# Seven half-row buffers, a single key tile in quarters, and a re-cut projection in a two-branch attention kernel

## The chip, the cores and the metric

The kernel runs on one core of a Trainium2 chip. The metric is the device time of one execution, in microseconds (us). The engines are PE (matrix product), ACT (ScalarE), DVE (VectorE), POOL (GpSimd) and SP, which only issues DMAs. They run their own instruction streams in order and wait for each other by semaphores.

## What is computed

The input is 4096 rows of 256 numbers. They are normalised (layer norm) and go through two branches whose results are added to the input. Branch 1, cut to what matters:

```python
def _yat_dense(x, w, b, alpha):
    dot = x @ w
    dist = sum(x*x, -1) + sum(w*w, 0) - 2.0*dot
    return (dot*dot / (dist + EPS) + b) * scale(alpha)
q, k, v = three such products, 16 heads of 16
attn = q @ k.T                       # per head, 4096 x 4096
sq = attn * attn
w = sq / (|q|^2 + |k|^2 - 2.0*sq + EPS)   # nsum is taken per query row
out = softmax(w) @ v ; out @ wo + bo
```

In the code the sum of norms is one number for a row of queries and a head. Branch 2 is a block of two layers over windows of 128 rows: q, k, v products with 8 heads of 64, l2-normalised q and k, rotary factors, softmax over this window and the one before it, an output product, layer norm, a gated two-matrix layer with gelu. It makes 2 x 32 = 64 windows.

## The kernel before

**Three phases.** `*_project` makes q, k, v of branch 1 and stores them in DRAM; `*_attend` does the attention over all heads, with branch 2 (`*_ffn`) woven in; `*_finish` adds up. The middle phase takes nearly all of the time.

**Projection.** First v for 32 row tiles (`dve_project` lines 287 to 298, POOL 222 to 234), then 32 blocks of 128 x 512 (`BLOCKS`: 8 groups of rows, q and k, two column halves). For a block PE makes the dot product (line 455), ACT the square and the base of the distance (377, 381), DVE the distance, its reciprocal, the quotient and bias with scale (320, 323, 330, 332), ACT the high bf16 part (408) and the square for the norm (389), POOL the rest and the low part (248, 242), ACT the middle part (394). A number is kept as three bf16 parts. The parts go to DRAM in eight stripes of 16 rows for each head (`Q_PARTS`, `K_PARTS`; line 201, one DMA for a stripe), so that one bf16 product with 128 contraction rows gives the scores at near f32 precision. Buffers of a block are double.

**Attention.** A tile of 128 queries against 4096 keys is a row of 8 pieces of 512. There are 16 x 32 = 512 rows, so 4096 pieces. All engines walk through the same list of steps, a step for a piece (`STEPS`), each with its own offset. At step st PE makes the scores of piece st + `SCORES` (line 631), transposes piece st - `TURN` (four products with the identity, 645, plus one that subtracts the row's maximum, 649), and, at every second step, weighs the values with two pieces (`WEIGH`, 660). ACT at the same step takes the exponential of the transposed piece (716) and squares the new scores into the `weights` tile (699). Scores and transposed pieces, one small product for each row (`ROW`, line 639) and the folded output (`FOLD`, 667) take turns in three PSUM banks (`NROT`): `SLOT` numbers the uses, and a use waits until the use three places before it was emptied by ACT. The weight of a key is rewritten as a constant over a denominator, pole minus 1.5 times the square. The denominators of a half row (2048 keys) are made in place: POOL does the first three pieces (line 843, 128 x 1536), ACT the fourth (`denominators`, line 707). POOL multiplies halves to pairs, quads and octs (849, 851, 855), DVE inverts the octs (758), multiplies back (765, 775), and the operation of line 785 gives the weights and their running maximum. `split_top` hands the maximum to PE. The `weights` tiles are `NW` = 3 full rows, thus six half rows; a piece is squared 14 steps ahead and transposed 10 steps behind, so 24 pieces are alive.

**Loads.** Keys of a head are one tile of 128 x 4096 bf16 in two buffers, loaded with the values at the head's row 3 of the head before (`load_head`); queries are one DMA for a row (line 594), four buffers.

**Branch 2.** Each engine's generator (`pe_ffn`, `act_ffn`, ...) is asked for one slot at the end of each step; 64 slots make a period of one window. The constants `PE_...`, `ACT_...`, `DVE_...`, `POOL_...` say in which slot a piece of work is done (line 891 on). `tops` (DVE, 1399) takes row maxima, scales them by -rinv (1412), `exponentials` (ACT, 1293) uses them as bias and rinv as scale. `rotate_q` and `rotate_k` (POOL) apply the rotary factors; only keys are multiplied by rinv before.

```python
    def bank(use):
        q = SLOT[use]
        if q >= NROT:
            pe.wait_ge(s["emptied"], q - NROT + 1)
        return t["rot"][q % NROT]
```

Of the kernel before, what the change touches and what calls it, by code (L numbers as in the profile page):

```python
# [23 lines left out]
Q_PARTS = (0, 0, 1, 1, 0, 2, 1, 2)  # L24
K_PARTS = (0, 1, 0, 1, 2, 0, 2, 1)
# [109 lines left out]
PARTS_STORED = 16 * NB  # L135


def project_tensors(nc, ctx):
    def sb(name, shape, dt=F32):
# [7 lines left out]
         "sel": sb("head_select", [P, P // DH]), "wcol": sb("w_norm_cols", [P, 2 * DC]),  # L147
# [14 lines left out]
PROJECT_SEMS = """weights xn_stored values_stored parts0_stored parts1_stored  # L162
    stats agg var normed power w_sums bv_scaled v_den v_dist v_inv den inv y0 y nsum norms_kept
    w_squares x_norm xT v_sq x_sq dot_sq dist_base high mid y_sq
    w_sums_ps x_turned v_dot dot x_sums norm_ps
    sel rstd unit v_ones v_y0 v_scaled v_done rest0 low"""


def sp_project(sp, dram, t, s, xload):
# [18 lines left out]
    part_order = {"q": Q_PARTS, "k": K_PARTS}  # L188
    sp.wait_ge(s["v_done"], T)
    sp.wait_ge(s["v_ones"], 1)  # L190
    for k in range(NBLK + 1):
# [4 lines left out]
        if k:  # L196
            g, i, n, c = BLOCKS[k - 1]
            b = (k - 1) % 2
            sp.wait_ge(s["low"], k)
            for blk, part in enumerate(part_order[n]):  # L200
                sp.dma_start(dram[n + "stack"][c * HPC:(c + 1) * HPC, blk * DH:(blk + 1) * DH, g * G:(g + 1) * G],
                             t["parts"][part][:, b, :]).then_inc(s[f"parts{b}_stored"], 16)


def pool_project(pool, t, s, keep):
    sel, y, den, dsq, vaug, parts, r1 = (t[k] for k in ("sel", "y", "den", "dsq", "vaug", "parts", "r1"))
    pool.memset(sel[:, :], 1.0).then_inc(s["sel"], 1)
# [13 lines left out]
    pool.memset(vaug[:, :, :, DH:DH + 1], 1.0).then_inc(s["v_ones"], 1)  # L221
    for i in range(T):
# [1577 lines left out]
```

## Time and profile before

| | |
|---|---|
| median of three runs | 8434.32 us (8431.64 to 8434.32) |
| the profiled execution | 8437.41 us, its span 8435.7 us |
| busy | PE 7588.8, DVE 7407.1, POOL 7174.6, ACT 6651.4 us |
| attention and branch 2 | about 425 to 8350 us of the span |
| DMA | mean 19 GB/s, 160.64 MB |

Busy times are unions of an engine's instruction spans. Instructions of ACT, DVE and PE overlap their neighbours a little, so the distance between two starts is shorter than the duration shown. A wait is charged to the engine whose signal came last. The number in square brackets in a timeline row is the idle time ahead of that instruction. A row of 512 query tiles has 8 pieces; 8 rows pass in one period of branch 2.

### The profile page before, as it was taken

How to read it: one execution, taken by the hardware profiler on the slowest of the kernel's cores; microseconds unless marked ns; L12 is line 12 of the kernel's file. 1: busy time of each engine (PE TensorE's matmuls, PEld its weight loads, DVE VectorE, ACT ScalarE, POOL GpSimd, SP SyncE). 2: the span in 40 equal slices, each digit the busy share in tenths (PEclk: the TensorE clock that was granted, in tenths of full speed). 3: DMA queues.
4: the chain of work that ended last, by engine and by line, in shares of the span. 5: the costliest groups of instructions: out<-in, count | busy, mean ns of one | idle time of the engine just before them, and what ended most of it. 6: DMA issues, size and time to landing. Idle time of an engine off the chain costs nothing.

```text
span 8435.7 us, 190473 instructions
## 1 busy us (share of the span) xinstructions
PE 7588.8 (90%) x70400; PEld 4898.4 (58%) x70400; DVE 7407.1 (88%) x11015; ACT 6651.4 (79%) x13815; POOL 7174.6 (85%) x6846
## 2 busy tenths in 40 slices
PE   6579999999999999999999999999999999999998
PEld 3245556556556655655655566565555656555555
DVE  7679889988988998898898899889989888988986
ACT  2378888888888888888888888888888888888885
POOL 4388888888888888888888888888888888888885
PEclk7689999999999999999999999999999999999999
DMA  3610000000000000000000000000000000000002
GB/s 84 160 44 7 15 7 15 8 6 16 7 15 7 15 7 6 15 8 15 7 18 24 8 15 8 15 7 7 15 7 15 7 15 7 7 15 7 8 6 86
DMA packets 311172, 160.64 MB, mean 19 GB/s; under 512 B 219534, under 2 KB 305124, under 8 KB 308196
## 3 DMA queue, kind: packets, MB, share of 16 engines
q1 hardware_dynamic: 310244, 148.46, 6.4%
q8 instruction: 559, 9.16, 0.5%
q14 instruction: 369, 3.02, 0.1%
HBM read 85.48 MB, written 62.91 MB: 18 GB/s over the span
## 4 chain that ended last, share of the span: by engine, by line
PE 27%; POOL 22%; DVE 21%; issue 16%; ACT 12%; DMA 0%; SPq 0%; DVEq 0%; POOLq 0%; ACTq 0%
DVE weights L785 9%; PE rotating_ps L645 8%; POOL pair L849 6%; DVE inverse_ps L775 5%; ACT weights_T L716 4%; POOL weights L843 4%; PE second_ps L1173 4%; PE rotating_ps L649 3%; POOL quad L851 3%; PE out_ps L660 3%; PE rotating_ps L631 3%; ACT weights L699 2%; POOL oct L855 2%; DVE f_top L1407 2%; DVE f_ntop L1412 2%
## 5 line engine op out<-in xcount | busy, mean ns | idle before, releaser
L716 ACT ACTIVATE weights_T<-rotating_ps 128x512 f32<-128x512 f32 x4096 | 2511.3, 613 | 1209.0 <-PE rotating_ps L649 1191.1
L699 ACT ACTIVATE weights<-rotating_ps,score_unit 128x512 f32<-128x512 f32 x4096 | 2895.8, 707 | 35.3 <-PE rotating_ps L631 35.3
L849 POOL TENSOR_TENSOR pair<-weights 128x1024 f32<-128x1024 f32 x1024 | 2423.1, 2366 | 485.6 <-issue 315.2
L645 PE MATMUL rotating_ps<-ident,weights 128*128 128x128 f32 x16384 | 2611.0, 282 | 241.1 <-ACT top_row L710 128.8
L645 PEld LDWEIGHTS rotating_ps<-ident,weights 128*128 128x128 f32 x16384 | 1876.4, 145 | 888.4 <-ACT weights_T L716 243.5
L758 DVE RECIPROCAL inverse_ps<-oct 128x256 f32<-128x256 f32 x1024 | 1802.7, 1760 | 386.5 <-POOL oct L855 311.7
L785 DVE CUSTOM_DVE_ANT_1 weights<-weights,inverse_ps,row_top 128x1024 f32<-128x1024 f32 x1536 | 1898.4, 1236 | 14.3 <-issue 0.7
L631 PE MATMUL rotating_ps<-k_stack,q_stack 128*128 128x512 bf16 x4096 | 1586.3, 388 | 217.8 <-ACT weights_T L716 184.5
L843 POOL TENSOR_SCALAR weights<-weights 128x1536 f32<-128x1536 f32 x1024 | 1508.9, 1474 | 94.7 <-ACT weights L699 8.9
L649 PE MATMUL rotating_ps<-top_row,minus_ones 128*128 128x512 bf16 x4096 | 1569.2, 383 | 0.0
L775 DVE TENSOR_TENSOR inverse_ps<-inverse_ps,pair 128x512 f32<-128x512 f32 x2048 | 1427.3, 697 | 125.0 <-DVE row_top L785 2.9
L851 POOL TENSOR_TENSOR quad<-pair 128x512 f32<-128x512 f32 x1024 | 1304.9, 1274 | 80.3
L660 PE MATMUL out_ps<-weights_T,head_values 128*32 128x128 f32 x32768 | 1328.2, 280 | 0.4 <-ACT out_T L720 0.4
L660 PEld LDWEIGHTS out_ps<-weights_T,head_values 128*32 128x32 f32 x32768 | 775.2, 109 | 703.3 <-issue 444.3
L631 PEld LDWEIGHTS rotating_ps<-k_stack,q_stack 128*128 128x128 bf16 x4096 | 398.8, 97 | 769.6 <-ACT weights_T L716 612.9
L765 DVE TENSOR_TENSOR inverse_ps<-inverse_ps,quad 128x512 f32<-128x512 f32 x1024 | 716.7, 700 | 111.8 <-DVE row_top L785 6.2
L855 POOL TENSOR_TENSOR oct<-quad 128x256 f32<-128x256 f32 x1024 | 745.9, 728 | 80.3
L707 ACT ACTIVATE weights<-weights,pole 128x512 f32<-128x512 f32 x1024 | 763.3, 745 | 0.0
L785 DVE CUSTOM_DVE_ANT_1 weights<-weights,inverse_ps 128x1024 f32<-128x1024 f32 x512 | 623.5, 1218 | 13.0
L1173 PE MATMUL second_ps<-f_sim,f_w 128*128 128x128 f32 (+1 forms) x3072 | 424.0, 281 | 85.5 <-ACT f_sim L1331 58.2
L1173 PEld LDWEIGHTS second_ps<-f_sim,f_w 128*128 128x128 f32 (+1 forms) x3072 | 375.0, 180 | 190.4 <-ACT f_sim L1331 75.4
L649 PEld LDWEIGHTS rotating_ps<-top_row,minus_ones 128*128 128x128 bf16 x4096 | 404.0, 99 | 0.0
(215 smaller groups left out, 8030.6 us busy)
## 6 DMA issues: line engine op xcount, KB each, us to landing
scratch_qstack<-part SPq DMA_DIRECT2D x128, 128.0 KB
scratch_kstack<-part SPq DMA_DIRECT2D x128, 128.0 KB
k_stack<-scratch_kstack SPq DMA_DIRECT2D x16, 1024.0 KB, 5.1
q_stack<-scratch_qstack SPq DMA_DIRECT2D x512, 32.0 KB, 1.8
scratch_values<-values SPq DMA_DIRECT2D x16, 512.0 KB, 7.3
head_values<-scratch_values SPq DMA_DIRECT2D x16, 512.0 KB, 6.0
f_rope_in<-in_rope SPq DMA_DIRECT2D x64, 128.0 KB, 2.2
x_tiles<-in_x SPq DMA_DIRECT2D x8, 512.0 KB, 7.5
```

What stands on the lines that cost most here:

```text
L631: pe.matmul(out[:, :], qst[n % 4][:, :], kst[h % 2][:, j * G:(j + 1) * G], start=True, stop=True).then_inc(s["filled"], 1)
L645: pe.matmul(out[:, j * P:(j + 1) * P], w[n % NW][:, c * P:(c + 1) * P], const["ident"][:, :], start=(j == 0), stop=False, is_transpose=Tru ...
L649: pe.matmul(out[:, :].rearrange("p (j q) -> p j q", j=4), t["minus"][:, :], t["mrow"][n % 2][:, :].unsqueeze(1).broadcast_to([P, 4, P]), s ...
L660: mm = pe.matmul(ops[j * VW:(j + 1) * VW, 0:P], va[(n // NT) % 2][:, keys, :], pt[m % NPT][:, j * P:(j + 1) * P], start=(g == 0), stop=(g ...
L699: act.activation(w[n % NW][:, j * G:(j + 1) * G], bank(("S", 8 * n + j))[:, :], ACT.Square, scale=keep["unit"][:, tile, h:h + 1]).then_inc ...
L716: act.activation(pt[m % NPT][:, :], bank(("T", m))[:, :], ACT.Exp).then_inc(s["emptied"], 1)
L758: dve.reciprocal(inv[k % 2][:, 0:Q8], p8[k % 2][:, :]).then_inc(s["oct_inv"], 1)
L775: dve.tensor_tensor(inv[k % 2][:, :], inv[(k + 1) % 2][:, :], other, ALU.mult).then_inc(s["pair_inv"], 1)
L785: dve.tensor_tensor_reduce(d, d, inv[k % 2][:, :].unsqueeze(1).broadcast_to([P, 2, Q4]), 0.5 * POLE * SHRINK, top[:, n % 4, at - 1:at] if ...
L843: pool.tensor_scalar(d[:, 0:HALF - G], d[:, 0:HALF - G], -1.5 * SHRINK, POLE * SHRINK, ALU.mult, ALU.add).then_inc(s["denoms"], 1)
L849: pool.tensor_tensor(pair[:, :], d[:, 0:Q2], d[:, Q2:HALF], ALU.mult).then_inc(s["pairs"], 1)
L851: pool.tensor_tensor(quad[:, :], pair[:, 0:Q4], pair[:, Q4:Q2], ALU.mult).then_inc(s["quads"], 1)
```

## The change

Projection: buffers of dot square, distance base and parts become three deep. The quotient moves from DVE to POOL, bias and scale from DVE to ACT, which makes the high part straight from the same input. For v, ACT prepares the distance base and applies the scale; PE has four banks in place of two. A part is stored once (three DMAs for a block in place of eight); the stripes are made when loading. The norm sums are one product of 512 columns for a block, transposed once for a group. Attention: seven half-row tiles, all lookahead constants larger by two; ACT makes two of the four pieces of denominators, POOL the other two; one key tile, refilled in quarters of 1024 columns by three DMAs each while the last row of the head before is still scored; values separately; queries by eight DMAs of 16 rows. Branch 2: POOL multiplies the queries by rinv, so that the scale of the exponentials and DVE's multiplication of the maxima go; several slots move.

```diff
-Q_PARTS = (0, 0, 1, 1, 0, 2, 1, 2)
-K_PARTS = (0, 1, 0, 1, 2, 0, 2, 1)
+Q_PARTS = (0, 0, 0, 1, 1, 1, 2, 2)
+K_PARTS = (0, 1, 2, 0, 1, 2, 0, 1)
...
+            for part in range(PARTS):
+                sp.dma_start(dram[n + "stack"][c * HPC:(c + 1) * HPC, part * DH:(part + 1) * DH, g * G:(g + 1) * G],
                              t["parts"][part][:, b, :]).then_inc(s[f"parts{b}_stored"], 16)
...
+    def quotient(k):
+        b = k % 2
+        pool.wait_ge(s["inv"], k + 1)
+        pool.tensor_tensor(dsq[:, k % 3, :], dsq[:, k % 3, :], den[:, b, :], ALU.mult).then_inc(s["y0"], 1)
...
-        dve.tensor_tensor(y[:, b, :], dsq[:, b, :], den[:, b, :], ALU.mult).then_inc(s["y0"], 1)
-        dve.wait_ge(s["y0"], k + 1)
-        dve.tensor_scalar(y[:, b, :], y[:, b, :], t["bcol"][n][:, c:c + 1], scale[:, i:i + 1],
-                          ALU.add, ALU.mult).then_inc(s["y"], 1)
...
+        act.activation(y[:, b, :], dsq[:, k % 3, :], ACT.Identity, bias=bias, scale=scale).then_inc(s["y"], 1)
+        act.activation(parts[0][:, k % 3, :], dsq[:, k % 3, :], ACT.Identity, bias=bias, scale=scale).then_inc(s["high"], 1)
...
+        pe.matmul(ps[6][0:H, :], t["sel"][:, (1 - c) * HPC:(1 - c) * HPC + H], t["ysq"][:, k % 2, :],
+                  start=(k % 4 == 0), stop=(k % 4 == 3)).then_inc(s["norm_ps"], 1)
...
-NW = 3
+NW = 7
+
+KEYS = 2 * G
+K_LOADS = 16 * 3
 NROT = 3
 NPT = 6
-SCORES = 14
-ROW, TURN, WEIGH = 9, 10, 12
-TAKE_OUT, FOLD = 20, 21
+SCORES = 16
+ROW, TURN, WEIGH = 11, 12, 14
+TAKE_OUT, FOLD = 22, 23
...
+    def load_keys(h, c):
+        cols = slice(c * KEYS, (c + 1) * KEYS)
+        if h:
+            sp.wait_ge(s["filled"], SLOT["S", 8 * (NT * h - 1) + 2 * c + 1] + 1)
+        if 2 * h + c // 2:
+            sp.wait_ge(s[f"k_loaded{c % 2}"], K_LOADS * (2 * h + c // 2))
+        for blk in range(0, NB, 3):
+            rows = min(3, NB - blk) * DH
+            sp.dma_start(t["kst"][blk * DH:blk * DH + rows, cols],
+                         dram["kstack"][h, 0:rows, cols]).then_inc(s[f"k_loaded{c % 2}"], 16)
...
+        for blk, part in enumerate(Q_PARTS):
+            sp.dma_start(t["qst"][n % 4][blk * DH:(blk + 1) * DH, :],
+                         dram["qstack"][h, part * DH:(part + 1) * DH,
+                                        i * P:(i + 1) * P]).then_inc(s[f"q_loaded{n % 4}"], 16)
...
+        if n % NT == 0 and j % 2 == 0:
+            pe.wait_ge(s[f"k_loaded{j // 2 % 2}"], K_LOADS * (2 * h + j // 4 + 1))
...
-        if piece(st + SCORES - 1) and (st + SCORES) % 4 == 0:
+        if piece(st + SCORES - 1) and (st + SCORES) % 4 in (0, 3):
             denominators(st + SCORES - 1)
...
-        pool.tensor_scalar(d[:, 0:HALF - G], d[:, 0:HALF - G], -1.5 * SHRINK, POLE * SHRINK, ALU.mult,
+        pool.tensor_scalar(d[:, 0:Q2], d[:, 0:Q2], -1.5 * SHRINK, POLE * SHRINK, ALU.mult,
                            ALU.add).then_inc(s["denoms"], 1)
         pool.wait_ge(s["denoms"], k + 1)
-        pool.wait_ge(s["last_denoms"], k + 1)
+        pool.wait_ge(s["last_denoms"], 2 * k + 2)
...
-PE_X_TURN, PE_K_DOT, PE_Q_DOT, PE_V_DOT, PE_Q_TURN, PE_K_TURN = 0, 4, 8, 16, 23, 25
-PE_SIMS, PE_S_TURN, PE_PV, PE_O_TURN, PE_WO = (28, 36), (44, 48), (52, 54), 58, 60
-PE_SHIFT, PE_H_TURN, PE_GATES, PE_LAST_GATES, PE_UP, PE_LAST_UP, PE_DOWN = 1, 9, (11, 12), 14, 16, 20, (21, 24)
-ACT_XT, ACT_K, ACT_Q, ACT_V, ACT_QT, ACT_KT = 1, 5, 9, 18, 24, 26
-ACT_EXPS, ACT_ST, ACT_OT = ((32, 33), (40, 41)), (45, 49), 59
-ACT_NORM, ACT_HT, ACT_GATES, ACT_LAST_GATES, ACT_GELU = 7, 10, 13, 15, 16
-DVE_SSQ, DVE_TOPS, DVE_SUMS, DVE_SCALE, DVE_X1 = 13, (32, 40), 45, 58, 63
-DVE_STATS, DVE_GATE, DVE_LAST_GATE, DVE_X2 = 4, 20, 22, 27
-POOL_SEAM, POOL_ROPE, POOL_NORMS, POOL_Q, POOL_K = 0, 2, (14, 15), (16, 17, 18), (19, 20, 21, 22)
+PE_X_TURN, PE_K_DOT, PE_Q_DOT, PE_V_DOT, PE_Q_TURN, PE_K_TURN = 0, 4, 6, 17, 23, 26
+PE_SIMS, PE_S_TURN, PE_PV, PE_O_TURN, PE_WO = (29, 37), (44, 49), (52, 54), 58, 60
+PE_SHIFT, PE_H_TURN, PE_GATES, PE_LAST_GATES, PE_UP, PE_LAST_UP, PE_DOWN = 1, 7, (9, 10), 14, 16, 20, (21, 24)
+ACT_XT, ACT_K, ACT_Q, ACT_V, ACT_QT, ACT_KT = 1, 4, 7, 18, 24, 27
+ACT_EXPS, ACT_ST, ACT_OT = ((33, 34), (40, 41)), (45, 50), 59
+ACT_NORM, ACT_HT, ACT_GATES, ACT_LAST_GATES, ACT_GELU = 6, 8, 11, 15, 16
+DVE_SSQ, DVE_TOPS, DVE_SUMS, DVE_SCALE, DVE_X1 = 11, (33, 40), 45, 57, 61
+DVE_STATS, DVE_GATE, DVE_LAST_GATE, DVE_X2 = 2, 20, 22, 28
+POOL_SEAM, POOL_ROPE, POOL_NORMS, POOL_Q, POOL_K = 0, 2, (14, 15), (16, 17, 18, 20), (19, 20, 21, 22)
...
-        act.wait_ge(s["neg_top"], 2 * i + hp // 2 + 1)
+        act.wait_ge(s["neg_top"], 4 * i + hp + e + 1)
...
-                           ACT.Exp, bias=f["ntop"][:, h:h + 1], scale=f["rinv"][:, h:h + 1],
+                           ACT.Exp, bias=f["ntop"][:, h:h + 1],
...
-        dve.scalar_tensor_tensor(out=f["ntop"][:, hs4], in0=f["top"][:, hs4], scalar=-1.0,
-                                 in1=f["rinv"][:, hs4], op0=ALU.mult, op1=ALU.mult).then_inc(s["neg_top"], 1)
+                              AX.X, ALU.max, negate=True).then_inc(s["neg_top"], 1)
...
+            pool.wait_ge(s["rinv"], RSQRT_OPS * (i + 1))
             pool.wait_ge(s["roped"], i + 1)
+            pool.tensor_tensor(q3, q3, rinv[:, 0:FH].unsqueeze(2).broadcast_to([P, FH, FD]),
+                               ALU.mult).then_inc(s["q_rot"], 1)
```

## Rows read from the trace of the kernel before

**Rows 1.** Page, part 1: busy time and share of the span.

```profile
PE 7588.8 (90%) x70400; PEld 4898.4 (58%) x70400; DVE 7407.1 (88%) x11015; ACT 6651.4 (79%) x13815; POOL 7174.6 (85%) x6846
```

**Rows 2.** Windows: length, busy PE, PEld, DVE, ACT, POOL, PE clock, DMA share, GB/s.

```profile
57.00:148.00 91.00, 66.51 (x129) 36.85 (x129) 85.08 (x96) 13.45 (x33) 75.81 (x96) 0.53 0.00 1
160.00:406.00 246.00, 149.80 (x385) 77.74 (x386) 171.64 (x137) 89.64 (x157) 72.23 (x62) 0.67 0.63 162
```

**Rows 3.** Waits from 1000 to 8000 us: total us, times, longest.

```profile
ACT weights_T L716 <- PE rotating_ps L649: 1041.9, 1463, 3.8
POOL pair L849 <- issue: 288.3, 172, 3.4
DVE inverse_ps L758 <- POOL oct L855: 237.9, 155, 2.1
...
DVE f_sim L1448 <- PE second_ps L1173: 105.3, 76, 2.7
...
ACT f_sim L1301 <- DVE f_ntop L1412: 90.2, 56, 1.8
...
PEld second_ps L1078 <- issue: 55.7, 112, 2.1
...
PEld second_ps L1143 <- DVE f_shared L1422: 43.0, 53, 2.8
ACT f_hn L1318 <- POOL f_ln_mean L1564: 38.6, 57, 1.0
...
PE rotating_ps L639 <- DVE top_parts L798: 1.3, 1, 1.3
```

**Rows 4.** Instruction groups from 1000 to 8000 us, by shape.

```profile
L699 ACT ACTIVATE weights<-rotating_ps,score_unit 128x512 f32<-128x512 f32 x3630 | 2567.6, 707 | 0.0
L843 POOL TENSOR_SCALAR weights<-weights 128x1536 f32<-128x1536 f32 x909 | 1339.5, 1474 | 78.0 <-ACT weights L699 1.7
L1412 DVE SCALAR_TENSOR_TENSOR f_ntop<-f_top,f_rinv 128x4 f32<-128x4 f32 x114 | 118.7, 1041 | 3.9
L1583 POOL TENSOR_TENSOR f_shared<-f_shared,f_rinv 128x512 f32<-128x512 f32 x56 | 58.3, 1042 | 0.0
```

**Rows 5.** Timeline of ACT: start, duration, line; idle ahead in brackets.

```profile
2148.56 0.76 ACT L707 ACTIVATE weights<-weights,pole 128x512 f32<-128x512 f32 x1
2149.17 0.63 ACT L716 ACTIVATE weights_T<-rotating_ps 128x512 f32<-128x512 f32 x1
2149.64 0.73 ACT L699 ACTIVATE weights<-rotating_ps,score_unit 128x512 f32<-128x512 f32 x1
...
2154.55 0.60 ACT L716 ACTIVATE weights_T<-rotating_ps 128x512 f32<-128x512 f32 x1 [0.57 <-PE rotating_ps L649]
```

**Rows 6.** Instruction groups of the projection, up to 480 us, by shape.

```profile
L323 DVE RECIPROCAL dist<-dist 128x512 f32<-128x512 f32 x32 | 107.3, 3353 | 1.1
...
L248 POOL TENSOR_TENSOR split_rest<-yat,part 128x512 f32<-128x512 f32 x32 | 38.4, 1201 | 134.4 <-ACT part L408 134.4
...
L320 DVE SCALAR_TENSOR_TENSOR dist<-p_ps,dist_base 128x512 f32<-128x512 f32 x32 | 22.0, 687 | 58.8 <-ACT dist_base L381 58.8
...
L295 DVE TENSOR_SCALAR dist<-dist,x_norms 128x256 f32<-128x256 f32 x32 | 20.2, 630 | 1.1
...
L408 ACT ACTIVATE part<-yat 128x512 bf16<-128x512 f32 x32 | 20.1, 629 | 145.1 <-DMA scratch_kstack<-part 86.1 <-DMA scratch_qstack<-part 52.1 <-DVE yat L332 7.0
```

**Rows 7.** Timeline of PE in the projection, two dot products of four matmuls.

```profile
304.43 3.46 PE L455 MATMUL p_ps<-xn_T,w_k 128*128 128x512 f32 x4
...
309.02 1.96 PE L455 MATMUL p_ps<-xn_T,w_k 128*128 128x512 f32 x4
```

**Rows 8.** SP's query DMA: durations of the issue min/median/max; then its landing.

```profile
L594 SPq DMA_DIRECT2D q_stack<-scratch_qstack x512: 319/320/3596, 426.0 to 8278.2; - x171
...
DMA to landing us min/median/max: 1.6/1.8/6.1
```

**Rows 9.** Page, part 6: the key tile's DMA, KB and us to landing.

```profile
k_stack<-scratch_kstack SPq DMA_DIRECT2D x16, 1024.0 KB, 5.1
```

More of the change, by code:

```diff
@@ L159, in project_tensors @@
     return t
[L162 to L166, printed above, removed]
+PROJECT_SEMS = """weights xn_stored values_stored parts0_stored parts1_stored parts2_stored
+    stats normed power w_sums v_den v_inv den inv nsum
+    w_squares x_norm xT v_sq v_dist v_scaled x_sq dot_sq dist_base y high mid y_sq
+    w_sums_ps x_turned v_dot dot x_sums norm_ps sums_taken sums_turned
+    sel rstd unit v_y0 v_done y0 rest0 low"""
 def sp_project(sp, dram, t, s, xload):
@@ new lines, in pool_project, with rest @@
+        if i:
+            add_bias(i - 1)
+    add_bias(T - 1)
+    def quotient(k):
+        b = k % 2
+        pool.wait_ge(s["inv"], k + 1)
+        pool.tensor_tensor(dsq[:, k % 3, :], dsq[:, k % 3, :], den[:, b, :], ALU.mult).then_inc(s["y0"], 1)
+    def rest(k):
+        b = k % 2
+        pool.wait_ge(s["y"], k + 1)
+        pool.wait_ge(s["high"], k + 1)
+        if k >= 2:
+            pool.wait_ge(s["low"], k - 1)
+        pool.tensor_tensor(r1[:, b, :], y[:, b, :], parts[0][:, k % 3, :], ALU.subtract).then_inc(s["rest0"], 1)
@@ L250, in pool_project, with low @@
+    def low(k):
+        b = k % 2
+        pool.wait_ge(s["mid"], k + 1)
+        if k >= 3:
+            pool.wait_ge(s[f"parts{k % 3}_stored"], PARTS_STORED * (k // 3))
+        pool.tensor_tensor(parts[2][:, k % 3, :], r1[:, b, :], parts[1][:, k % 3, :], ALU.subtract).then_inc(s["low"], 1)
+    for k in range(NBLK + 2):
+        if k < NBLK:
+            quotient(k)
+        if 1 <= k <= NBLK:
+            rest(k - 1)
+        if k >= 2:
+            low(k - 2)
     unit, nsum, ntmp = (a.rearrange("p t h -> p (t h)") for a in (keep["unit"][:, :, :], t["nsum"][:, :, :], t["ntmp"][:, :, :]))
-    pool.wait_ge(s["norms_kept"], 1)
+    pool.wait_ge(s["nsum"], NG + 1)
@@ L504, in after_project @@
     eng.wait_ge(s["values_stored"], 16 * H)
-    eng.wait_ge(s["parts0_stored"], PARTS_STORED * (NBLK // 2))
-    eng.wait_ge(s["parts1_stored"], PARTS_STORED * (NBLK // 2))
+    for b in range(3):
+        eng.wait_ge(s[f"parts{b}_stored"], PARTS_STORED * ((NBLK + 2 - b) // 3))
 NT = T
@@ L549, in bank @@
         return ctx.enter_context(nc.psum_tensor(name + "_ps", [P, G], F32))
-    return {"kst": [sb(f"k_stack{i}", [P, S], BF16) for i in range(2)],
+    return {"kst": sb("k_stack", [P, S], BF16),
             "qst": [sb(f"q_stack{i}", [P, P], BF16) for i in range(4)],
@@ L730, in act_attend @@
         square(*piece(m))
[L731 removed]
+        if m and m % 4 in (0, 3):
             denominators(m - 1)
@@ L923, in ffn_tensors @@
          "ps": [ctx.enter_context(nc.psum_tensor(f"second_ps{i}", [P, G], F32)) for i in range(2)]}
-    f.update({n: sb(n, [P, FH]) for n in ("top", "ntop", "rs", "rsi")})
+    f.update({n: sb(n, [P, FH]) for n in ("ntop", "rs", "rsi")})
     sh = f["shared"]
```

322 lines of the change are left out of this document (171 added, 151 removed).

## The prediction

> **What bounds the kernel now.** I read the page's busy times first, then the busy times by stage, then the waits of the steady stretch from 1000 to 8000 us, then ACT's timeline. On the page four engines are between 79% and 90% busy [rows 1]; no single one is full, so the question is who waits for whom. In the steady stretch 3630 pieces are squared in 7000 us [rows 4], 1.928 us for a step, 123.4 us for the 64 steps of a window of branch 2. The 4096 steps make 7898 us of the 8437.4 us of the profiled execution; the projection takes some 425 us ahead of them.
>
> The waits [rows 3] form an order. PE practically never waits for DVE's row maxima (1.3 us in all): the ring of half-row tiles doesn't hold PE up. POOL waits ahead of the pairs for ACT's denominators (the row calls it "issue", 288.3 us). DVE waits for POOL's octs (237.9 us) and for PE (105.3 us). ACT waits 1041.9 us for PE's transposed pieces in 1463 of its steps, and PE in turn waits for ACT to empty one of the three rotating banks. So the head of the line is the pair PE and ACT, tied by three banks, and DVE and POOL, busy as they are, follow it. What the other engines take from this pair is short: ACT for `ntop` 90.2, ACT for `ln_mean` 38.6, PE for the scaled output 43.0, PE for the rotated queries or keys 55.7 us (this last is called "issue"; the instruction before it in program order is fed by POOL). Sum 227.5 us in 7000, 4.0 us a window, 256 us in the whole loop.
>
> **Projection.** The v stretch takes 91 us for 32 tiles and DVE is busy in 85 of them [rows 2]: it bounds. The change takes the addition of the norms off DVE, 0.63 us a tile [rows 6], 20 us in all; the new work of ACT and the scale (ACT is busy 13.5 us of the 91) is beside it. In the blocks DVE is busy 171.6 of 246 us and the DMA engines 63% [rows 2]; 7.7 us a block. What ends the waits is the store: ACT's high part waits 86.1 + 52.1 us for DMAs, and POOL waits 134.4 us behind it [rows 6]. Three stores for eight and three buffers take this away. What is late next is DVE: 0.69 + 3.35 us [rows 6], 4.1 us with gaps, as quotient and bias leave it. POOL then has three products of 1.2 us [rows 6], 3.7 us with gaps; ACT six operations of 0.6 us and a quarter of the squares, about 3.7; these two lie beside DVE, just. PE: a dot product of four matmuls takes 1.96 us at the full clock and 3.46 at the low one [rows 7]; with the norm product (two passes of the same width, half of a dot) and a quarter of the x sums, itself a dot's worth, it is 1.75 x 1.96 = 3.4 us or 1.75 x 3.46 = 6.1 us. The granted clock was 0.67 there, between the levels of 1.2 and 2.4 GHz, with PE 61% busy; it was 1.2 GHz nearly all through the v stretch (0.53) [rows 2]. I take 4.4 us a block: (7.7 - 4.4) x 32 = 105 us. Bounds: 4.1 gives 115, PE at 1.2 GHz gives 51. The end of the projection loses its last DMA waits and gains a transposition of sums: -5 us.
>
> **Denominators.** ACT gets 1024 more operations. The one there now starts 0.61 us before the next exponential [rows 5], so 625 us of ACT's time, 9.8 us a window. POOL gives back a third of 1474 ns [rows 4], 0.49 us for a half row, 7.9 us a window, less the new product of the queries, 1.04 us [rows 4]; POOL isn't ahead of the pair, so this only shortens DVE's waits. Of ACT's 625 us, a part falls where ACT would stand idle for PE anyway, as ahead of the exponential at 2154.55, where 0.57 us were idle, and a part where it stands nowhere idle, as in the three rows from 2148.56 on [rows 5]. The extra operation comes in the step with the maxima's copy and in the one with the fold, 16 places in a window. I went through the window from 2049 us: at 8 of the 16 places an idle time of 0.4 us or more follows, at 8 none. The latter cost 8 x 0.61 = 4.9 us; a part of such a lag is made up at the next idle time, so I take 4.1 us a window, 260 us in all. Bounds: 0 (all 1041.9 us of idle time are used first) and 625 us (banks come free late each time, and PE shifts by it). I take the value near the lower middle, as 40% of the steps have an idle time of 0.71 us on average [rows 3].
>
> **What branch 2 gives back.** The multiplication of the maxima goes (114 of 1.04 us [rows 4], 2.1 us of DVE a window), each exponential pair waits for its own reduction alone, the wait for `ntop` ends. The output is scaled one slot sooner, ahead of a reciprocal; the rotated queries come from a POOL that is less behind, although a step longer; the row factors start two slots earlier. I count 220 of the 256 us. The value product leaves slot 16, where it stood behind the `up` product, and the copies of k and q move next to their products, so that ACT copies while PE transposes: 0 to 2.5 us a window, taken 1.25, 80 us. That is the least supported term.
>
> **Lookahead.** Two more steps for DVE and POOL each. As PE didn't wait for the maxima, this alone brings no more than the terms above; it is the cover under which DVE's and POOL's shifts cost nothing. Filling and draining get two steps each longer, against an earlier first pair and a shorter drain elsewhere: +5 us.
>
> **Loads.** SP's waits for scores stand ahead of its loads for branch 2, but they fall in slots 42 to 48, where SP has no load that is due. A quarter of the keys is free two pieces before PE is through the next quarter: the next head needs it seven steps later, 13.5 us. Three issues of about 0.4 us and a landing, which for the whole tile took 5.1 us [rows 9], fit in. Queries: eight issues of 0.32 us [rows 8] are 2.6 us of SP in each row of 15.4 us, landing 1.8 us; the load runs some eight steps ahead. I count 0; if the cover were gone, each head would cost up to 5 us, 15 times, 75 us, and late queries up to 2.6 us a row.
> The Trainium skill, DMA: Bandwidth & Descriptors, section Bandwidth, speaks against this edit: transfers under 64 KB are dominated by descriptors, and one should batch towards 1 MiB; a query row goes from one transfer of 32 KB to eight of 4 KB. Its section on the cost of a transfer puts about 2 us on each. Were these served one after another, eight would take 16 us, longer than a row (an estimate from that page), and PE would wait in each row; the row of 1.8 us to landing agrees with the size of the cost, and no trace here shows eight at once.
>
> **The sum.** 8437.4 - 20 - 105 - 5 + 5 + 260 - 220 - 80 = 8272 us, 1.9% under the 8434.3 us of the median; the profiled execution lies 3 us above that.
>
> **Rivals.**
> (a) The forecast, own range 8190 to 8380: chance 0.5.
> (b) ACT's idle time swallows the denominators, so that PE and ACT gain what they lost to others. For it: 18.4 us of idle time in front of exponentials a window against 9.8 us asked. Against it: half of the places have none. 8272 - 260 = 8012; with a part exposed, 8010 to 8190. Chance 0.23.
> (c) Buffers were the bound after all and the ring runs at DVE's pace. DVE's waits for POOL and PE, 237.9 + 105.3 us [rows 3], and the removed 118.7 us [rows 4] are 6.6% of the loop, 521 us: 8437 - 125 - 521 = 7791. Against it stands the 1.3 us. Chance 0.03.
> The Trainium skill, Perfetto Trace Analysis, section Identifying Performance Opportunities, says that a gap which repeats can mean too little SBUF or PSUM for the next tile; by it the seventh tile would help, as in (c). The repeating gap here is at the PSUM banks, whose number stays three.
> (d) Slower: ACT becomes the bound of the pair. From an exposure of about 0.75 on, with nothing from the moved slots, 625 x 0.75 = 470: 8437 - 125 - 220 + 470 = 8562, with all exposed 8717. It decides against the gains when more than some 7 us of the 9.8 are exposed. For it: stretches of ten steps without idle time; copies, exponentials and gelu lie on ACT too. Chance 0.15.
> (e) The cuts balance: projection at the low clock (+54) and two thirds exposed, near 8430. Chance 0.09. That the change doesn't do what it says I leave at nothing: each edit is plain in the diff.
>
> **Numbers.** A measurement of this kernel tells about 0.2% (17 us) from no change. Faster by more: all of (a) to (c) and a little of (e), 0.79; within it 0.06; slower 0.15. To hold 8 in 10 the range takes in (a), (e), nearly all of (b) and the mildest of (d): 8030 to 8480.
>
> **What would show it.** The first squares of attention some 130 us sooner, no DMA wait before the high part; if a block takes 6 us with the clock near 0.5, the clock term fell. In the loop: busy ACT close to PE's; the waits of ACT for `ntop` gone; POOL's idle time larger and DVE's wait for octs near nothing; a wait of PE for maxima still near zero. If ACT's wait for PE falls by 9.8 us a window and the step stays at 1.93 or less, (b) or (a) holds; if PE's waits for the bank grow instead and the step is above 1.97, (d). A wait of PE for key or query DMAs at head starts would refute the loads. The prediction is wrong if a step takes less than 1.87 or more than 1.97 us.

## The result and the profile after

The changed kernel takes 8309.2 us (median of four runs, 8307.3 to 8313.2), against 8434.3 before: ratio 0.9853, 95% interval 0.9836 to 0.9870. It is 124 us faster; 8272 with 8030 to 8480 was predicted. The profiled execution took 8307.7 us, its span 8306.2.

The page, parts 1 and 4 (busy time; the chain of work that ended last):

```profile
PE 7383.9 (89%) x69160; PEld 4853.8 (58%) x70240; DVE 7218.2 (87%) x10793; ACT 7234.5 (87%) x14935; POOL 6812.7 (82%) x6911
...
PE 49%; ACT 40%; issue 7%; POOL 1%; DVE 1%; DMA 1%; SPq 0%; ACTq 0%; another core or an unknown queue 0%; DVEq 0%; POOLq 0%
```

PE's matmuls are counted 69160 times for 70240 weight loads; in the steady loop the missing records are those of score products (2670 of 3635 in the instruction groups), so PE's busy time here is a lower bound.

Against [rows 1] ACT has 583 us more of work, POOL 362 less, DVE 189 less. Part 4 of the page of the kernel before, which the prediction doesn't use, is

```profile
PE 27%; POOL 22%; DVE 21%; issue 16%; ACT 12%; DMA 0%; SPq 0%; DVEq 0%; POOLq 0%; ACTq 0%
```

So POOL and DVE made 43% of the chain before and have left it (1% each now): it runs through PE and ACT.

Windows of the kernel after, columns as in [rows 2]: the v stretch, the blocks, the steady loop.

```profile
45.00:125.00 80.00, 54.50 (x184) 33.96 (x183) 65.19 (x64) 46.72 (x111) 44.90 (x64) 0.84 0.00 1
140.00:290.00 150.00, 112.17 (x228) 30.97 (x226) 123.02 (x74) 116.03 (x190) 110.81 (x95) 0.89 0.64 132
1000.00:8000.00 7000.00, 6336.24 (x60773) 4205.67 (x61736) 6173.96 (x9279) 6242.20 (x12890) 5851.00 (x5903) 1.00 0.05 11
```

The blocks now have four engines at 74% to 82% and a granted clock of 0.89; it was 0.67 [rows 2].

Waits of the kernel after from 1000 to 8000 us, columns as in [rows 3]:

```profile
ACT weights_T L808 <- PE rotating_ps L740: 722.5, 1087, 1.8
POOL pair L941 <- issue: 470.3, 252, 3.2
...
DVE f_x L1519 <- PE second_ps L1244: 229.6, 57, 4.4
PE rotating_ps L736 <- ACT weights_T L808: 201.6, 286, 1.2
POOL pair L941 <- ACT weights L799: 201.1, 145, 3.2
```

ACT's waits for `ntop` and `ln_mean` and DVE's for the octs [rows 3] are not in this list any more. ACT's wait for PE fell from 1041.9 to 722.5 us, and POOL's idle time ahead of the pairs grew. PE's waits for ACT's emptied banks grew (the rows of the transposes and of the score products together from 257.6 to 384.0 us). No row is left in which PE or ACT waits for POOL or DVE.

Instruction groups of the same stretch, columns as in [rows 4]:

```profile
L792 ACT ACTIVATE weights<-rotating_ps,score_unit 128x512 f32<-128x512 f32 x3635 | 2613.0, 719 | 0.0
L736 PE MATMUL rotating_ps<-ident,weights 128*128 128x128 f32 x14540 | 2314.5, 282 | 297.0 <-ACT weights_T L808 201.6 <-ACT head_raw L818 66.7 <-ACT weights L792 10.8
...
L867 DVE TENSOR_TENSOR inverse_ps<-inverse_ps,pair 128x512 f32<-128x512 f32 x1817 | 1266.4, 697 | 110.3 <-DVE row_top L877 1.4 <-issue 0.5
L943 POOL TENSOR_TENSOR quad<-pair 128x512 f32<-128x512 f32 x909 | 1160.0, 1276 | 71.3
L935 POOL TENSOR_SCALAR weights<-weights 128x1024 f32<-128x1024 f32 x909 | 951.1, 1046 | 76.4
L857 DVE TENSOR_TENSOR inverse_ps<-inverse_ps,quad 128x512 f32<-128x512 f32 x908 | 635.5, 700 | 98.6 <-DVE row_top L877 4.7
```

3635 pieces in 7000 us are 1.926 us a step, for 3630 and 1.928 [rows 4]. Over 4096 steps that is about 10 us. So nearly the whole gain lies ahead of the loop, and the start of attention's first squares shows it (timeline of ACT's squares, kernel after, then before; duration min/median/max, first and last start):

```profile
L792 ACT ACTIVATE weights<-rotating_ps,score_unit x7: 677/685/687, 316.8 to 321.6; 128x512 f32<-128x512 f32 x7
```

```profile
L699 ACT ACTIVATE weights<-rotating_ps,score_unit x11: 679/710/746, 432.8 to 439.7; 128x512 f32<-128x512 f32 x11
```

116 us sooner. The question for the runs is what the many edits inside the loop did to each other, that their sum is next to nothing.

### The profile page after: what moved, and what is told of

The parts are those of the page before. It is cut to its first block, busy times and chain, and to the rows that moved or that the text cites. A ratio compares the mean times of both kernels' runs of the same rounds, so it can differ in the third digit from the quotient of the medians.

```text
span 8306.2 us, 193696 instructions
## 1 busy us (share of the span) xinstructions
PE 7383.9 (89%) x69160; PEld 4853.8 (58%) x70240; DVE 7218.2 (87%) x10793; ACT 7234.5 (87%) x14935; POOL 6812.7 (82%) x6911
## 4 chain that ended last, share of the span: by engine, by line
PE 49%; ACT 40%; issue 7%; POOL 1%; DVE 1%; DMA 1%; SPq 0%; ACTq 0%; another core or an unknown queue 0%; DVEq 0%; POOLq 0%
PE rotating_ps L736 14%; ACT weights_T L808 14%; ACT weights L792 10%; PE rotating_ps L740 6%; PE out_ps L753 6%; PE second_ps L1265 5%; ACT weights L799 5%; PE rotating_ps L723 4%; PE second_ps L1227 3%; ACT f_sim L1393 3%; PE second_ps L1306 2%; PE second_ps L1203 2%; PE second_ps L1244 2%; PE second_ps L1148 1%; ACT f_shared L1400 1%
## 5 line engine op out<-in xcount | busy, mean ns | idle before, releaser
L808 ACT ACTIVATE weights_T<-rotating_ps 128x512 f32<-128x512 f32 x4096 | 2552.4, 623 | 859.6 <-PE rotating_ps L740 825.1
L792 ACT ACTIVATE weights<-rotating_ps,score_unit 128x512 f32<-128x512 f32 x4096 | 2942.4, 719 | 33.2 <-remote 27.7
L736 PEld LDWEIGHTS rotating_ps<-ident,weights 128*128 128x128 f32 x16384 | 1829.1, 142 | 1048.8 <-ACT weights_T L808 444.1
L850 DVE RECIPROCAL inverse_ps<-oct 128x256 f32<-128x256 f32 x1024 | 1801.5, 1759 | 127.2 <-POOL oct L947 46.6
L799 ACT ACTIVATE weights<-weights,pole 128x512 f32<-128x512 f32 x2048 | 1551.8, 758 | 0.0
L943 POOL TENSOR_TENSOR quad<-pair 128x512 f32<-128x512 f32 x1024 | 1306.6, 1276 | 80.3
L723 PE MATMUL rotating_ps<-k_stack,q_stack 128*128 128x512 bf16 x3016 | 1153.8, 383 | 233.9 <-ACT weights_T L808 202.4
L935 POOL TENSOR_SCALAR weights<-weights 128x1024 f32<-128x1024 f32 x1024 | 1071.4, 1046 | 92.4 <-ACT weights L792 6.5
```

Of the source, the lines that this page charges most:

```text
L723: pe.matmul(out[:, :], qst[n % 4][:, :], kst[:, j * G:(j + 1) * G], start=True, stop=True).then_inc(s["filled"], 1)
L736: pe.matmul(out[:, j * P:(j + 1) * P], score_piece(t, 8 * n + g)[:, j * P:(j + 1) * P], const["ident"][:, :], start=(j == 0), stop=False, ...
L792: act.activation(score_piece(t, 8 * n + j), bank(("S", 8 * n + j))[:, :], ACT.Square, scale=keep["unit"][:, tile, h:h + 1]).then_inc(s["em ...
L799: act.activation(d, d, ACT.Identity, bias=t["pole"][:, :], scale=-1.5 * SHRINK).then_inc(s["last_denoms"], 1)
L808: act.activation(pt[m % NPT][:, :], bank(("T", m))[:, :], ACT.Exp).then_inc(s["emptied"], 1)
L850: dve.reciprocal(inv[k % 2][:, 0:Q8], p8[k % 2][:, :]).then_inc(s["oct_inv"], 1)
```

## The experiments

All ratios are to the kernel before, run beside each kernel on its chip; differences are differences of ratios times 8434 us, with the 95% interval that the two ratios give. An expectation speaks of "the theory" and of rivals: the first is what the author held most likely.

| kernel | median us | ratio | interval |
|---|---|---|---|
| after | 8309.2 | 0.9853 | 0.9836 to 0.9870 |
| old_projection | 8427.6 | 0.9991 | 0.9982 to 1.0000 |
| act_one_of_four | 8065.4 | 0.9565 | 0.9552 to 0.9578 |
| third_piece_left_out | 8064.2 | 0.9561 | 0.9548 to 0.9574 |
| six_half_rows | 8342.5 | 0.9892 | 0.9878 to 0.9905 |
| slots_of_before | 8385.2 | 0.9932 | 0.9919 to 0.9944 |
| branch2_of_before | 8490.0 | 1.0053 | 1.0041 to 1.0066 |
| four_banks | 10764.3 | 1.2747 | 1.2727 to 1.2766 |
| four_banks_one_of_four | 11176.1 | 1.3235 | 1.3217 to 1.3253 |
| before_two_of_four | 8568.1 | 1.0161 | 1.0147 to 1.0175 |
| before_two_of_four_branch2 | 8452.1 | 1.0024 | 1.0015 to 1.0033 |
| two_banks | 9218.5 | 1.0928 | 1.0912 to 1.0945 |
| one_of_four_six_rows | 8339.8 | 0.9888 | 0.9875 to 0.9902 |

**old_projection.** `*_project` as before, the rest as after; only the order in which the stripes are stored follows the new loads.

```diff
-    part_order = {"q": Q_PARTS, "k": K_PARTS}
+    part_order = {"q": K_PARTS, "k": K_PARTS}
```

(a diff to the kernel before; `K_PARTS` is the new 0, 1, 2, 0, 1, 2, 0, 1)

> The kernel after with the projection of the kernel before (eight stripes stored from two buffers, norms added on DVE, bias on DVE); all of attention and branch 2 as after. Theory: the projection's part adds up with the rest, its 116 us (first squares at 316.8 us after, 432.8 before) come back and the loop keeps its step of 1.926 us: 8309 + 116 = 8425, between 8410 and 8440. It leaves for everything else together 8 to 12 us. Rival: a part of the gain was given back in the first window, as the loop starts before its other inputs; then it comes to less, 8360 to 8400, and the loop's part is larger than the step tells.

Measured: 116 ± 16 us slower than after, the theory. What the whole rest of the change brings, seen from before, is 8 us, interval 0 to 15.

**act_one_of_four.** ScalarE's added denominators go back to GpSimd.

```diff
-        if piece(st + SCORES - 1) and (st + SCORES) % 4 in (0, 3):
+        if piece(st + SCORES - 1) and (st + SCORES) % 4 == 0:
             denominators(st + SCORES - 1)
...
-        pool.tensor_scalar(d[:, 0:Q2], d[:, 0:Q2], ...
+        pool.tensor_scalar(d[:, 0:HALF - G], d[:, 0:HALF - G], ...
...
-        pool.wait_ge(s["last_denoms"], 2 * k + 2)
+        pool.wait_ge(s["last_denoms"], k + 1)
```

> The kernel after, but ScalarE makes one of four denominator pieces and GpSimd three, as before. Theory of the prediction: of the 625 us of added ScalarE work 260 lie on the path of the pair PE and ACT, and GpSimd has room: 8309 - 260 = 8050, step 1.86 us. Rival 1 (rival b of the prediction): ScalarE's idle time swallows them, so nothing comes back: 8290 to 8320. Rival 2: GpSimd (busy 5851 of 7000 us, and 909 half rows x 0.43 us = 390 us more, 89%) becomes late, since the groups of DVE wait for its octs again: slower than after, 8320 to 8400, with DVE's wait for the octs back at over 200 us in 7000.

**third_piece_left_out.** The same for ScalarE, with the same conditions and wait, while GpSimd stays as after. The kernel leaves out the denominators of the third piece of each half row altogether; the one line of arithmetic that changes for it is shown.

```diff
-        act.activation(score_piece(t, 8 * n + j), bank(("S", 8 * n + j))[:, :], ACT.Square,
+        act.activation(score_piece(t, 8 * n + j), bank(("S", 8 * n + j))[:, :], ACT.Exp if j % 4 == 2 else ACT.Square,
```

> Left out: the denominators of the third piece of each half row (its scores go through Exp in place of Square, so that the products stay away from zero); GpSimd's work stays as after, ScalarE has 1024 operations fewer. It takes ScalarE's cost apart from GpSimd's. Theory: 260 us come off, 8050, and ScalarE's wait for PE's transposed pieces grows from 722 back to about 1000 us in 7000. Rival b: 8290 to 8320, the whole 625 us goes into that wait. If this one is faster and the kernel with GpSimd's three pieces isn't, GpSimd is what ties there.

Measured: 243 ± 18 and 246 ± 18 us faster than after. The two don't differ beyond their intervals, so GpSimd carries the pieces for nothing that can be seen. Waits from 1000 to 8000 us of act_one_of_four:

```profile
ACT weights_T L808 <- PE rotating_ps L740: 1027.3, 1687, 1.9
...
DVE inverse_ps L850 <- POOL oct L947: 105.0, 86, 2.2
...
POOL pair L941 <- issue: 64.9, 39, 2.8
```

and its group of squares in the same stretch:

```profile
L792 ACT ACTIVATE weights<-rotating_ps,score_unit 128x512 f32<-128x512 f32 x3725 | 2604.8, 699 | 0.0
```

ACT's wait for PE is 0.199 us a step in the kernel after (722.5 / 3635) and 0.276 here (1027.3 / 3725): over 4096 steps, 315 us of the added work went into idle time and 243 became time. GpSimd is nearly full (the wait ahead of the pairs is down to 64.9 us) and DVE waits for it again, yet the path doesn't feel it. This kernel beats both: 367 us, 4.4% under the kernel before.

**six_half_rows.** The kernel after with one tile and two steps of lookahead less.

```diff
-NW = 7
-SCORES = 16
-ROW, TURN, WEIGH = 11, 12, 14
-TAKE_OUT, FOLD = 22, 23
+NW = 6
+SCORES = 14
+ROW, TURN, WEIGH = 9, 10, 12
+TAKE_OUT, FOLD = 20, 21
```

> The kernel after with six half-row tiles and two steps less lookahead everywhere (14 scores ahead, 9, 10, 12 and 20, 21). Theory: PE doesn't wait for the row maxima, the ring isn't the bound: within 20 us of 8309. Rival c: the seventh tile is the cover under which the shifted denominators are free; then PE or ACT waits for DVE's maxima and the step goes from 1.926 to 1.94 or more, 8360 to 8450.

Measured: 33 ± 18 us slower, between the two theories; step 1.937 us (3613 in 7000). Waits from 1000 to 8000 us:

```profile
DVE inverse_ps L850 <- POOL oct L947: 240.7, 153, 2.9
...
ACT f_hn L1410 <- POOL f_ln_mean L1648: 76.3, 56, 1.7
```

PE's wait for the maxima is 0.4 us here. What came back in the rows is not that wait but GpSimd's lateness in branch 2: PE and ACT wait 94.3 us for POOL and DVE, none in the kernel after. The tile and the two steps go together in this edit; neither was tried alone.

**slots_of_before** and **branch2_of_before.** The first puts back the slot constants shown in the diff of the change (all but `POOL_Q`), the second also the code of branch 2.

> The kernel after with branch 2's slots put back to those of before (query and value products 8 and 16, sims 28 and 36, gates 11 and 12, scale 58 and so on); the queries' four steps on GpSimd keep their slots. Theory of the prediction: the moved slots alone are worth 80 us, 8309 + 80 = 8390, between 8309 and 8470. After the first four runs the whole of branch 2 and its slots must be worth some 230 us (8434 - 8309 - 116 for the projection + 244 for the denominators - 33 for the lookahead), so this can be up to that if the slots, and not the normalised queries, carry it. Rival: the slots do nothing, 8300 to 8320.

> The kernel after with all of branch 2 as before: the queries not normalised, the maxima multiplied on DVE, the scale in the exponentials, the slots of before. Theory: what the first four runs leave for it, 8434 - 8309 - 116 + 244 - 33 = 220 us: 8530, between 8510 and 8550, with ScalarE's waits for the negated maxima and the ln mean back at some 90 and 40 us in 7000. The prediction had 220 + 80: 8610. Rival: what ScalarE gets more of is what made these waits dear; then the parts don't add up, and this is under 8480 or over 8600.

Measured: 67 ± 18 us for the slots; 169 ± 18 us for all of branch 2, so about 102 for the queries and the maxima (not run alone). The slots agree with the predicted 80 us within the interval (8385 for 8390); branch 2 as a whole lies under the theory's 8510 to 8550 and just above the rival's 8480. The waits for the negated maxima that I expected back in the second are not there; they are 5.9 us even with six tiles once the denominators are moved (before_two_of_four, below), so it is not the seventh tile that ends most of them. The granted clock differs instead. Four windows of slots_of_before, columns as in [rows 2]:

```profile
4000.00:4010.00 10.00, 9.59 (x96) 5.69 (x94) 9.51 (x16) 9.03 (x21) 9.35 (x9) 1.00 0.05 8
4010.00:4020.00 10.00, 8.28 (x66) 4.78 (x67) 8.51 (x14) 7.61 (x17) 6.43 (x5) 0.83 0.01 2
4020.00:4030.00 10.00, 7.71 (x70) 4.32 (x68) 9.12 (x13) 9.27 (x25) 8.02 (x7) 0.99 0.03 5
4030.00:4040.00 10.00, 9.67 (x93) 6.71 (x93) 9.45 (x16) 8.67 (x18) 6.27 (x6) 0.84 0.01 3
```

At 0.83 and 0.84 a part of the stretch ran at 1.2 GHz. PE was busy 8.3 of 10 us in the first of the two, and 7.7 in the stretch ahead of the second. From 1000 to 8000 us, 80 of the 700 stretches of 10 us have a granted clock under 0.95 in slots_of_before and 115 in branch2_of_before; it is 9 in the kernel after and 34 before. The mean clock of the three goes 0.998, 0.982, 0.974 and the pieces done in these 7000 us 3635, 3596, 3552: less by 1.1% and 2.3%, with the clock less by 1.6% and 2.5%. So the slots' worth goes with the clock at least as well as with any wait. That the clock is the cause was not tried apart; it and PE's pauses come together. It isn't the whole of what branch 2 is worth: in the pair before_two_of_four and before_two_of_four_branch2, below, the mean clock of the same 700 stretches is 0.995 and 0.997, and the second is still 116 us faster.

**four_banks** and **four_banks_one_of_four.** A fourth rotating bank, for which DVE's inverses leave PSUM.

```diff
-            "ops": bank("out"), "inv": [bank(f"inverse{i}") for i in range(2)]}
+            "ops": bank("out"), "inv": [sb(f"inverse{i}", [P, G]) for i in range(2)]}
...
-NROT = 3
+NROT = 4
```

> The kernel after with four rotating banks in place of three; the two tiles of inverses, of which DVE alone reads and writes, go from PSUM to SBUF for it. Theory: three banks tie PE and ACT, whose waits for each other (ACT 722.5 us for PE, PE some 400 us for ACT in 7000) shrink with a fourth: 2 to 4% sooner, 7980 to 8150, ACT's wait under 500. Rival 1: the two are bound by the order of their own work, not by the number of banks: within 30 us of 8309. Rival 2: the inverses in SBUF make DVE's products longer (697 ns and 1236 ns now) and DVE becomes late: slower than 8309.

> The same four banks, and ScalarE makes one of four denominators as in act_one_of_four (8065 us). Theory: both gains join as long as GpSimd and DVE have room; but GpSimd already waits only some 250 us in 7000 there, so the most that is to be had is 3.5%: 7800 to 7950, with GpSimd's or DVE's wait at the head. Rival 1: GpSimd is full, 8000 to 8065, no gain. Rival 2: inverses in SBUF cost DVE and GpSimd more than the bank gives: slower than 8065.

Measured: 2441 us and 2852 us slower than the kernel after: rival 2 in both. Groups of four_banks from 1000 to 8000 us, to be set beside the same lines of the kernel after above:

```profile
L867 DVE TENSOR_TENSOR inverse<-inverse,pair 128x512 f32<-128x512 f32 x1385 | 1603.8, 1158 | 83.9 <-DVE row_top L877 0.9 <-issue 0.4
L943 POOL TENSOR_TENSOR quad<-pair 128x512 f32<-128x512 f32 x692 | 1310.7, 1894 | 54.3
...
L935 POOL TENSOR_SCALAR weights<-weights 128x1024 f32<-128x1024 f32 x693 | 1070.1, 1544 | 58.2
L857 DVE TENSOR_TENSOR inverse<-inverse,quad 128x512 f32<-128x512 f32 x692 | 999.7, 1445 | 74.7 <-DVE row_top L877 3.2
```

DVE's products take 1158 and 1445 ns for 697 and 700, POOL's quads 1894 for 1276 and its denominators 1544 for 1046, although nothing of POOL's own operands moved. This pair of runs says nothing on the number of banks.

**two_banks.** The test that leaves DVE alone.

```diff
-NROT = 3
+NROT = 2
```

> The kernel after with two rotating banks in place of three; nothing else. The test with four banks had to move DVE's inverses and says nothing on the banks. Theory: the banks tie PE and ScalarE; with two, PE can fill only one while the other is emptied, and the waits between the two grow by 0.2 us a step or more: over 9000. Rival: the order of the work binds them, not the number of banks: under 8450.

Measured: 907 ± 20 us slower than after. Waits from 1000 to 8000 us:

```profile
ACT weights_T L808 <- PE rotating_ps L740: 1273.9, 1904, 2.0
POOL pair L941 <- issue: 1157.4, 458, 4.3
...
PE rotating_ps L736 <- ACT weights_T L808: 640.2, 869, 1.6
```

PE's wait for ACT at its transposes triples (201.6 before this edit), all of PE's waits for ACT go from 586 to 1071 us, and ACT's for PE grows by three quarters. That banks tie the two holds on the side of fewer; what a fourth would bring stays open, since it can't be had here without moving DVE's inverses.

**before_two_of_four** and **before_two_of_four_branch2.** From the other end: the kernel before with the denominators of the change (its two conditions, GpSimd's width and wait, as in the diff of the change), then with the new branch 2 as well.

> The kernel before, but ScalarE makes two of the four denominator pieces and GpSimd two; nothing else. The parts measured one at a time from the end (projection 116, denominators -243, lookahead 33, branch 2 169) sum to 75 us of gain; 124 are there, so 49 us are not in any part. Theory: GpSimd, late in the kernel before (DVE waits 237.9 us for its octs in 7000), is relieved by the same edit, so the denominators cost less there than at the end: 8434 + 243 - 49 = 8628, between 8600 and 8650, with DVE's wait for octs gone. Rival 1: the parts add up here, 8677, and the 49 us are in the loads of keys and queries. Rival 2: ScalarE's idle time of 1042 us takes more of them, under 8560.

> The same, and branch 2 with its slots as after; projection, the ring of three rows and the loads as before. Against old_projection (8428) only the seventh half row with its two steps of lookahead and the loads of keys and queries are missing. Theory: the loads cost and bring nothing, the lookahead 33 us: 8460. Rival: the loads bring what no part explains, 8428 + 33 + 49 = 8510; or they cost, under 8450.

Measured: 136 ± 12 us slower than before, 8568, between the theory's range and rival 2; then 116 ± 14 us faster than that, and from there to old_projection (seventh tile, loads) 28 ± 11 us more, where the tile alone is worth 33 ± 18 by six_half_rows. So the loads cost and bring nothing that can be seen (-5 ± 21 us). Waits of before_two_of_four from 1000 to 8000 us:

```profile
PE second_ps L1078 <- POOL f_shared L1594: 6.6, 14, 0.5
ACT f_sim L1301 <- DVE f_ntop L1412: 5.9, 14, 0.7
PE second_ps L1143 <- DVE f_shared L1422: 2.0, 1, 2.0
```

These three are all that PE and ACT wait for DVE and POOL there. ACT's wait for `ntop` was 90.2 us [rows 3]: moving the denominators all but ended it, with not a line of branch 2 touched. The page, part 4, shows the same: POOL and DVE, 43% of the chain before, are 8% here.

```profile
PE 48%; ACT 35%; issue 8%; POOL 6%; DVE 2%; DMA 0%; SPq 0%; ACTq 0%; another core or an unknown queue 0%; POOLq 0%; DVEq 0%
```

The new branch 2 brings waits of this kind back, and is faster all the same. Waits of before_two_of_four_branch2, the same stretch:

```profile
ACT f_hn L1318 <- POOL f_ln_mean L1556: 77.2, 56, 1.5
...
PE second_ps L1078 <- POOL f_shared L1590: 18.3, 53, 0.7
```

All waits of PE and ACT for DVE and POOL go from 14.5 to 96.9 us with it, and no row has any once the seventh tile and the new loads are there (old_projection).

**one_of_four_six_rows.** Both edits undone, branch 2 and projection new.

> ScalarE makes one of four denominators as in act_one_of_four (8065 us), and six half rows with two steps less of lookahead. GpSimd is nearly full there (it waits some 175 us in 7000), so if the seventh tile has a worth of its own it is here: theory, more than the 33 us that it is worth in the kernel after: 8110 to 8250. Rival: 8065 + 33 = 8098 or less, the ring is not what holds GpSimd's lateness off the path.

Measured: 272 ± 16 us slower than act_one_of_four, more than the theory's bound; and the same as six_half_rows (3 ± 16 us). Waits of one_of_four_six_rows from 1000 to 8000 us:

```profile
POOL pair L941 <- issue: 361.0, 223, 2.7
DVE inverse_ps L850 <- POOL oct L947: 360.5, 156, 3.9
...
ACT f_hn L1410 <- POOL f_ln_mean L1648: 106.9, 56, 2.2
...
PE second_ps L1170 <- POOL f_shared L1682: 76.3, 57, 1.7
...
ACT f_sim L1393 <- DVE f_ntop L1497: 28.9, 57, 0.9
...
PE rotating_ps L731 <- DVE top_parts L890: 6.9, 9, 1.3
```

With the 0.7 us of one more row, PE and ACT wait 219.7 us for DVE and POOL here and 1.6 us in act_one_of_four. POOL is late for branch 2 and yet waits 361 us ahead of its pairs; with two more steps of lookahead that wait is 64.9 us. I read this as POOL using its free time ahead instead of standing still for squares that aren't made yet; no run shows that apart. The chain of work that ended last, of one_of_four_six_rows:

```profile
POOL 34%; PE 31%; ACT 16%; issue 11%; DVE 6%; DMA 1%; SPq 1%; POOLq 0%; ACTq 0%; DVEq 0%
```

POOL leads it, where it has 1% in the kernel after.

So the time of the kernel in us by who makes the third piece and how many tiles there are (new branch 2, new projection):

| | six half rows | seven |
|---|---|---|
| ScalarE two of four | 8342 | 8309 |
| ScalarE one of four | 8340 | 8065 |

## Why the prediction was right, and where it wasn't

The time fell in the range, 37 us above the forecast, in case (a), but the sum came right by errors that cancel. The terms, in us, as predicted and as the runs have them from before to after and from after backwards:

| term | predicted | added to before | removed from after |
|---|---|---|---|
| projection | -130 | | -116 |
| denominators on ScalarE | +260 | +136 | +243 |
| branch 2 and its slots | -300 | -116 | -169 |
| lookahead, fill, loads | +5 | -28 | -33 (lookahead) |

The middle column was measured step by step (denominators, then branch 2, then tile and loads), and the last step, the projection, is the -116 beside it; these add up to -124 by construction. The last column takes each edit alone out of the finished kernel and adds up to -75.

- **The frame: "DVE and POOL, busy as they are, follow it" failed.** In the kernel before, POOL and DVE are 22% and 21% of the chain, PE and ACT 39%. The sum of 227.5 us of waits was also read off unevenly: 43.0 and 55.7 are rows of PE's weight loads (PEld), where PE's own rows have 18.1 and 26.9; with them it is 175.1 us. The steps that failed below all took the pair PE and ACT to be alone at the head of the line.
- **Projection: right, term by term.** The first reciprocal of a block starts at 132.8 us for 151.7 before (-18.9; -20 predicted), the last at 277.7 for 392.3, so a block takes 4.67 us for 7.76 (-95.7 for 31 blocks; -105 predicted with 4.4), and the rest is -1.4 for -5. The waits for stores nearly went, and the granted clock rose from 0.67 to 0.89 with PE 75% busy. Mis-sized: ACT's two new passes, taken at 0.6 us each (groups up to 320 us, kernel after):

```profile
L452 ACT ACTIVATE yat<-dot_sq,b_q,yat_scale 128x512 f32<-128x512 f32 x16 | 13.0, 813 | 16.8 <-DMA scratch_qstack<-part 8.7 <-POOL dot_sq L247 4.2 <-DMA scratch_kstack<-part 3.8
...
L453 ACT ACTIVATE part<-dot_sq,b_q,yat_scale 128x512 bf16<-128x512 f32 x16 | 12.8, 798 | 0.0
```

- **Denominators: right in size from the kernel after, 243 for 260, and for the stated reason** (a part is idle time, a part is not: 315 of 558; the 625 by start distances were a little too many). It holds where POOL and DVE are out of the way. Added to the kernel before, where the sum used it, they cost 136, as the same edit relieved POOL: the waits of PE and ACT for POOL and DVE fall from 175.1 to 14.5 us there. With six tiles and the new branch 2 the edit costs nothing (3 ± 16 us). The step "POOL isn't ahead of the pair, so this only shortens DVE's waits" failed: [rows 3] already had the waits of PE and ACT for POOL and DVE that it ends.
- **Branch 2: a step that failed.** "I count 220 of the 256 us" took the waits of [rows 3] as branch 2's own to give back. They were lateness of POOL and DVE: with the denominators moved and branch 2 untouched 14.5 us are left, with the seventh tile 0.5 (branch2_of_before), and the new branch 2 raises them, from 14.5 to 96.9. So the 116 to 169 us that it does bring are not in these rows. With it go 55 to 60 us less of ACT's busy time in the whole span (7242.7 to 7187.6, and 7294.4 to 7234.5), and, where the seventh tile is there, a steadier clock; what carries the rest stays open. The slots' 67 lie near the 80, but whether for the reason given or by the clock no run tells.
- **Lookahead: the other step that failed.** "This alone brings no more than the terms above" rested on PE's 1.3 us of waiting for maxima. That row is a direct wait only. The tile with its two steps is worth 33 us in the change and 272 us where GpSimd keeps its three pieces, where the waits that come back are for POOL's work in branch 2. Rival (c) named the buffers, but as a ring at DVE's pace and with 521 us; that didn't happen.
- **Loads: right.** No wait of PE for keys or queries in the loop, and 28 against 33 us above. DMA issues of the kernel after, KB each and us to landing:

```profile
q_stack<-scratch_qstack SPq DMA_DIRECT2D x4096, 4.0 KB, 1.6
k_stack<-scratch_kstack SPq DMA_DIRECT2D x128, 96.0 KB, 2.3
```

  Served one after another, eight of 1.6 us would be 12.8 us of a row's 15.4; no row of waits shows even that. The rule of the Trainium skill, DMA: Bandwidth & Descriptors, section Bandwidth, against transfers under 64 KB, shows no cost here: no wait of PE or ACT for these loads is in the rows. The 2 us of its section on the cost of a transfer are fitted there to transfers issued by GpSimd; these are issued by SP and land in 1.6 us.
- **Rivals.** (b) holds for 315 of the 558 us, which went into idle time; had all of it, the time would have been 8066. (d) didn't happen: over half of the work fell into idle time. (e) is added up wrongly: 8272 + 54, with two thirds of 625 us in the place of the 260, is 8483 and not 8430, just outside the range. What would show it: the waits for `ntop` gone, POOL idle, step under 1.97, all as written; ACT's wait fell by 5.7 us a window (0.287 to 0.199 us a step), not by 9.8, and PE's waits for the banks grew too, which the prediction had as a sign of (d), while the step stayed at 1.926: the two signs were not exclusive.

The two large errors have one source, POOL's lateness counted once as branch 2's and not set against the denominators, and opposite signs: -300 for -116 and +260 for +136 cancel to 60 us; with 14 too much for the projection and 33 too little for the lookahead, 41 are left (37 to the forecast, which starts from the profiled execution). That the sum came so near was luck; its parts were not that good.

## What to carry to other kernels

Waits of the critical pair for one late engine are a single account: moving that engine's work and giving it more lookahead draw on the same account, so price each edit with the other in place, and run the 2 x 2 table; here the corner without the moved work was 243 us better than the whole change. A short direct wait doesn't prove that a buffer is idle; look for the late engine in the other work it shares, and in the chain that ended last: before the change it had POOL and DVE at 43%, where the direct waits of PE and ACT for them were 175.1 of 7000 us. And a step moved off a nearly full engine is only a gain if that engine is on the path after the other edits.

## What the hardware showed unexpectedly

With DVE's inverses in SBUF instead of PSUM, DVE's two-input products go from 697 to 1158 and from 700 to 1445 ns, and POOL's own operations, quads 1276 to 1894, denominators 1046 to 1544 ns, with it: the kernel takes 30% longer. The Trainium skill, GPSIMD Engine Reference, section Specifications, says that GpSimd's SBUF interfaces are shared with VectorE and contend with instructions of two SBUF inputs; the rows agree, as the products that have one input in PSUM take 697 and 700 ns beside a POOL that is 82% busy. DVE's reciprocal of one SBUF input (1759 ns after) takes 1750 ns in four_banks, unchanged.

ScalarE's squares of the same shape take 719 ns on average in the kernel after, 699 in act_one_of_four and 693 in two_banks. I had taken a duration to be fixed. It doesn't simply follow how busy ACT is: in four_banks ACT is busy 4770.7 of the 7000 us, the least of these, and the squares take 720 ns. Why they differ, no run tells.
